# Mixed products regrouped, diagonal blocks last, and new static orders in an eight-core graph kernel

**Profiler page.** The page is one execution under the profiler, slowest core; times in us unless marked ns, Lnnn a source line. Parts: engine busy times, 40 slices in busy tenths (PEclk is TensorE's granted clock), DMA queues, the critical chain, the costliest instruction groups (busy, mean ns, idle before and its releaser), DMA issues.

```text
span 283.6 us, 7390 instructions; the slowest of 8 cores (279.5 to 283.6 us)
## 1 busy us (share of the span) xinstructions
PE 265.4 (94%) x2611; PEld 169.4 (60%) x2611; DVE 243.7 (86%) x675; ACT 180.6 (64%) x432; POOL 175.6 (62%) x218
## 2 busy tenths in 40 slices
PE   6899999999999999999999999979999979999870
PEld 2555667757776656666675765656756545566540
DVE  2899999979888988998999999767967999879786
ACT  1546999999999876969279699953323621334300
POOL 4699995057939999369626359698653432415563
PEclk9999999999999999999999999997999999999995
DMA  6991005005195803293901529958400250002333
GB/s 154 320 295 48 2 6 165 2 15 191 41 284 185 186 2 74 39 127 62 146 7 37 113 59 161 84 39 124 139 1 2 48 101 3 0 0 60 77 125 111
DMA packets 51716, 25.77 MB, mean 91 GB/s; under 512 B 43104, under 2 KB 49504, under 8 KB 51552
## 3 DMA queue, kind: packets, MB, share of 16 engines
q1 hardware_dynamic: 50528, 23.86, 39.3%
q10 hardware_dynamic: 1152, 1.45, 2.0%
HBM read 13.24 MB, written 1.57 MB: 52 GB/s over the span
## 4 chain that ended last, share of the span: by engine, by line
PE 82%; DVE 6%; DMA 4%; POOL 3%; issue 2%; ACT 1%; SPq 0%; DVEq 0%; ACTq 0%
PE ps L558 35%; PE ps L564 15%; PE ps L659 11%; PE ps L632 7%; PE ps L674 6%; PE ps L619 5%; DMA wt<-nat 2%; DMA x_res<-in_x 2%; PE ps L607 1%; PE ps L683 1%; PE ps L625 1%; DVE xn L897 1%; DVE ln_st L872 1%; POOL wd L536 1%; DVE xn L893 1%
## 5 line engine op out<-in xcount | busy, mean ns | idle before, releaser
L703 ACT ACTIVATE sp<-sp,neg_max 128x512 f32<-128x512 f32 x96 | 69.2, 727 | 7.1 <-DVE neg_max L841 6.9
L558 PE MATMUL ps<-w,ht 128*128 128x384 f16 x432 | 73.5, 326 | 0.0
L841 DVE CUSTOM_DVE_ANT_0 sp<-ps,maskb 128x512 f32<-128x512 f32 x96 | 63.5, 685 | 6.6 <-PE ps L674 2.9
L558 PEld LDWEIGHTS ps<-w,ht 128*128 128x128 f16 x432 | 42.0, 98 | 26.8 <-issue 0.6
L1123 POOL TENSOR_TENSOR w<-hf,w 128x384 f16<-128x384 f32 x32 | 31.0, 974 | 37.5 <-ACT w L794 37.3
L564 PE MATMUL ps<-ident,sp 128*128 128x128 f32 x288 | 39.1, 280 | 0.0
L564 PEld LDWEIGHTS ps<-ident,sp 128*128 128x128 f32 x288 | 32.3, 142 | 7.0 <-issue 3.5
L719 ACT ACTIVATE pt<-ps 128x512 f32<-128x512 f32 x58 | 32.7, 600 | 1.8 <-PE ps L564 1.5
L1127 POOL TENSOR_TENSOR nat<-sp,nat 128x512 f16<-128x512 f32 x24 | 27.6, 1167 | 8.3 <-ACT nat L710 8.3
L659 PE MATMUL ps<-w,wt 128*128 128x384 f16 x144 | 27.0, 333 | 0.6 <-issue 0.5
L769 ACT ACTIVATE ht<-ps 128x384 f16<-128x384 f32 x16 | 7.5, 490 | 28.1 <-PE ps L564 28.1
(11 more groups left out here) (100 smaller groups left out, 508.3 us busy)
## 6 DMA issues: line engine op xcount, KB each, us to landing
u_sb<-in_weights SPq DMA_DIRECT2D x4, 576.0 KB, 6.4
adj_mix<-in_adj SPq DMA_DIRECT2D x2, 1024.0 KB, 7.5
row_t<-in_rows SPq DMA_DIRECT2D x1, 1920.0 KB, 12.1
adj_mix<-in_weights SPq DMA_DIRECT2D x3, 576.0 KB, 5.1
out<-x_res SPq DMA_DIRECT2D x8, 192.0 KB, 2.1
maskb<-in_adj SPq DMA_DIRECT2D x4, 256.0 KB, 11.8
maskb<-in_adj ACTq DMA_DIRECT2D x4, 256.0 KB, 2.8
pt<-in_weights SPq DMA_DIRECT2D x2, 384.0 KB, 10.6
```

The lines of the kernel that those rows point to most:

```text
L558: last = nc.tensor.matmul(dst, left(c, a), right(c, b), start=(n == 0), stop=(n == len(terms) - 1))
L703: nc.scalar.activation(sp[:, r, :], sp[:, r, :], ACT.Exp, bias=neg_max[:, n:n + 1], scale=-1.0, accum_out=z_att[:, n:n + 1]).then_inc(expe ...
L841: nc.vector.tensor_tensor_reduce(sp[:, r, :], ps[:, SCORE_BANKS[n % G], :], maskb[:, t, :], -SCORE_SCALE, BIG, ALU.add, ALU.min, neg_max[: ...
```

**Timings so far.**

| quantity | value |
|---|---|
| time, median of 3 runs | 284.44 us (282.79 to 285.14) |
| span of the profiled execution, slowest core | 283.6 us |
| spans of the 8 cores | 279.5 to 283.6 us |
| TensorE matmul busy | 265.4 us (94%) |
| VectorE busy | 243.7 us (86%) |
| ScalarE busy | 180.6 us (64%) |
| GpSimd busy | 175.6 us (62%) |

**Task.**

```python
h = relu(layernorm(x))
scores = q @ k.T / sqrt(32) + beta * adj        # 12 heads of 32
scores = where(adj > 0, scores, -9e15)
x = x + softmax(scores) @ v
h = relu(layernorm(x))
for layer in range(2):
    a = softmax(h @ h.T / sqrt(384)) * adj
    attn = a / (a.sum(-1) + 1e-10)
    hl, hs, hr = h @ wl.T + bl, h @ ws.T + bs, h @ wr.T + br
    ctx = (attn * upper) @ hl + diag(attn)[:, None] * hs + (attn * lower) @ hr
    h = relu(layernorm(ctx) * g + b)
x = x + h
```

**Patch.** Four things change. The 12 mixed products of a layer are no longer taken tile by tile with all three matrices each: matrices 0 and 1 of all tiles come first, then matrix 2 of all tiles. A context product takes its off-diagonal blocks first, and waits for the cut diagonal block only ahead of its last two terms. Waits for a PSUM bank are for its last reader alone (for a score bank, the masking of its own last block; for a `tu` bank, the one engine that took it). And the slots, lags and the rule for banks are replaced by written lists, one for each engine, that now also hold scores (`sc`), masking (`ms`) and exponentials (`xp`); every engine's order and the bank of every piece is new.

```diff
+def product_of(k):
+    layer, n = divmod(k, MATS * T)
+    return (layer, n // 2, n % 2) if n < 2 * T else (layer, n - 2 * T, 2)
...
-put("pr", 1, 119.21, 120.38, 120.38, 120.81, 120.81, 124.01, 127.51, 129.5, 129.5, 129.5, 132.15, 146.01,
...
+PE_ORDER = """
...
+    tu.1.38-39 sc.1.11 ot.1.7 pr.0.23 cx.0.4-5 pv.1.8-9 tu.1.44 ot.1.8-9 cx.0.6-7 tu.1.45-47 xt.1.0 pv.1.10-11
+    xt.1.1 pr.1.0 ot.1.10-11 pr.1.1-3 xt.1.2-3 pr.1.4 u.1.0-3 pr.1.5-11 cx.1.0-2 xt.1.4 cx.1.3 xt.1.5 pr.1.12-13
+    xt.1.6 pr.1.14 xt.1.7 pr.1.15 u.1.4-7 pr.1.16-23 cx.1.4-7
+"""
...
+DVE_ORDER = """
...
+    pr.1.23 ex.1.7 wd.1.5 wt.1.7 cx.1.4 la.1.12 cx.1.5 lb.1.12 la.1.13 cx.1.6 la.1.14 lb.1.13 cx.1.7 la.1.15
+    lb.1.14 fo.1.1-2 lb.1.15 fo.1.3
+"""
...
                 if before == "scores":
-                    pe.wait_ge(masked, B * UNITS)
+                    pe.wait_ge(masked, B * UNITS - G + SCORE_BANKS.index(bank) + 1)
                 elif before and before[0] == "tu":
-                    wait_taken(pe, before[1], before[2])
+                    vector = taken_by_vector(before[1], before[2])
+                    pe.wait_ge(pt_ready[vector], takes(before[1], before[2], vector))
...
                 elif kind == "pr":
-                    layer, t, mat = k // (MATS * T), k % (MATS * T) // MATS, k % MATS
+                    layer, t, mat = product_of(k)
...
                     wait_input(pe, "wt", b, k)
-                    wait_both(pe, wd_ready, POOL_BLOCKS, PER["wt"], b, k)
                     pe.wait_ge(pr_lo, 2 * T * (LAYERS * b + layer + 1))
-                    terms = [(side, c) for c in range(T) for side in range(2)
-                             if c == t or (c > t and side == 0) or (c < t and side == 1)]
+                    terms = [(int(c < t), c) for c in range(T) if c != t] + [(0, t), (1, t)]
                     n = 0
                     for side, c in terms:
+                        if (side, c) == (0, t):
+                            wait_both(pe, wd_ready, POOL_BLOCKS, PER["wt"], b, k)
...
-            for n in SLOT_RANGE:
-                if 0 <= n + AHEAD < B * UNITS and (n + AHEAD) % G == 0:
-                    group_scores(*divmod(n + AHEAD, UNITS))
-                for late in range(2):
-                    for s in ORDER["pe"].get((n, bool(late)), ()):
-                        piece(*s)
+            for s in ORDER["pe"]:
+                piece(*s)
```

More of the change, by code:

```diff
@@ L87 @@
 SCORE_BANKS, SIDE_BANKS = (0, 1, 4, 5), (2, 3, 6, 7)
-AHEAD = 2
-EXP_AHEAD = 0
 WARM_FIRST, WARM_TURNS, WARM_FOLD = 12, (0, 2, 7, 3), 4
[L99 to L158, removed]
-put("pr", 1, 119.21, 120.38, 120.38, 120.81, 120.81, 124.01, 127.51, 129.5, 129.5, 129.5, 132.15, 146.01,
-    173.39, 176.98, 177.5, 178.96, 191.44, 198.09, 199.15, 210.2, 210.5, 215.02, 243.92, 254.98)
@@ L161 @@
[L161 to L175, removed]
[11 rows of a table removed]
-}
-HELD = {"cx": 0.85, "h1": 1.73, "ot": 1.11, "pr": 1.49, "pv": 0.99, "qk": 2.31, "tu": 1.19, "u": 0.91, "v": 1.04, "wt": 6.43, "xt": 1.84}
@@ L193, in lag @@
[L193 to L207, removed]
-    return out
-def place_banks():
[L213 to L222, removed]
-    return table
@@ L226, in free_from, with listed @@
[L226 to L230, removed]
+def listed(text):
+    out = []
+    for token in text.split():
+        kind, b, span = token.split(".")
+        first, _, last = span.partition("-")
+        out += [(kind, int(b), k) for k in range(int(first), int(last or first) + 1)]
+    return out
+PE_ORDER = """
+    h1.0.0-3 qk.0.0-2 v.0.0 sc.0.0 v.0.1 qk.0.3 sc.0.1 tu.0.0-2 qk.0.4 tu.0.3 sc.0.2 v.0.2 tu.0.4-7 v.0.3 sc.0.3
+    tu.0.8-11 pv.0.0-1 sc.0.4 tu.0.12 ot.0.0 tu.0.13 qk.0.5 pv.0.2 sc.0.5 ot.0.1-2 tu.0.14-19 h1.1.0-1 pv.0.3
+    tu.0.20 h1.1.2-3 pv.0.4 sc.0.6 tu.0.21 ot.0.3 qk.1.0 tu.0.22-23 sc.0.7 tu.0.24-25 qk.1.1 tu.0.26 pv.0.5
+    tu.0.27 sc.0.8 tu.0.28-31 qk.1.2 ot.0.4-5 sc.0.9 tu.0.32-33 pv.0.6-7 tu.0.34 sc.0.10 ot.0.6 tu.0.35-38
+    qk.1.3 ot.0.7 tu.0.39-40 sc.0.11 pv.0.8-9 tu.0.41-42 ot.0.8 v.1.0 tu.0.43-44 ot.0.9 sc.1.0 pv.0.10
+    tu.0.45-47 v.1.1 ot.0.10 pv.0.11 sc.1.1 ot.0.11 v.1.2 qk.1.4 xt.0.0 qk.1.5 v.1.3 sc.1.2 tu.1.4-5 pr.0.0-1
+    xt.0.1-3 tu.1.6 sc.1.3 tu.1.7 u.0.0-2 pr.0.2-3 u.0.3 tu.1.12 pr.0.4 pv.1.0-1 sc.1.4 pr.0.5 tu.1.13-14
+    pr.0.6-8 tu.1.15 pr.0.9-11 sc.1.5 pv.1.2 ot.1.0-1 cx.0.0-1 ot.1.2 sc.1.6 tu.1.20 cx.0.2-3 xt.0.4 pv.1.3-4
+    tu.1.21-23 pr.0.12 xt.0.5-6 sc.1.7 xt.0.7 pr.0.13 u.0.4-5 ot.1.3 u.0.6 sc.1.8 tu.1.28 u.0.7 ot.1.4 pv.1.5
+    tu.1.29 pr.0.14 tu.1.30-31 pr.0.15-16 pv.1.6-7 sc.1.9 ot.1.5-6 pr.0.17-20 tu.1.36-37 sc.1.10 pr.0.21-22
+    tu.1.38-39 sc.1.11 ot.1.7 pr.0.23 cx.0.4-5 pv.1.8-9 tu.1.44 ot.1.8-9 cx.0.6-7 tu.1.45-47 xt.1.0 pv.1.10-11
+    xt.1.1 pr.1.0 ot.1.10-11 pr.1.1-3 xt.1.2-3 pr.1.4 u.1.0-3 pr.1.5-11 cx.1.0-2 xt.1.4 cx.1.3 xt.1.5 pr.1.12-13
+    xt.1.6 pr.1.14 xt.1.7 pr.1.15 u.1.4-7 pr.1.16-23 cx.1.4-7
@@ new lines @@
+"""
+PE_BANKS = """
+    23672367 23726726 37267367 23672362 37263726 37263276 32736237 62673267 32732732 73627367 32736237 27327323
+    26732637 26372637 62376237 37623762 63726372 63726376 32763276 32763236 73273623 72637276 32372601 37245601
+    37245601 37264052 61370452 61370452 61370452 63107452 6310
+"""
+ACT_ORDER = """
+    wm.0.0 h1.0.0-2 wm.0.1 h1.0.3 co.0.0 wr.0.0 qk.0.0-1 wr.0.1 qk.0.2 wm.0.3 xp.0.0-2 qk.0.3 tu.0.0-1 xp.0.3
+    tu.0.2 xp.0.4 qk.0.4 xp.0.5-7 tu.0.3 tu.0.5 xp.0.8-11 tu.0.6 tu.0.8-9 xp.0.12-13 tu.0.10-11 pv.0.0-1
+    xp.0.14-17 qk.0.5 tu.0.12 pv.0.2 xp.0.18-19 tu.0.14 tu.0.16-17 xp.0.20 h1.1.0-1 xp.0.21 pv.0.3 tu.0.20
+    h1.1.2-3 wm.0.5 xp.0.22 pv.0.4 xp.0.23-25 qk.1.0 tu.0.21 xp.0.26 tu.0.22 xp.0.27-28 tu.0.24-25 qk.1.1
+    xp.0.29 pv.0.5 xp.0.30-31 tu.0.27-30 xp.0.32-35 mm.1.0 tu.0.32 xp.0.36 tu.0.33 qk.1.2 pv.0.6-7 tu.0.34
+    xp.0.37-38 tu.0.36-38 xp.0.39-40 qk.1.3 mm.1.1 xp.0.41-42 mm.1.2 pv.0.8-9 tu.0.40-41 xp.0.43-44 tu.0.42-43
+    xp.0.45-47 pv.0.10 tu.0.45 xp.1.0 tu.0.46-47 tu.1.0 wm.0.8 pv.0.11 xp.1.1 tu.1.1 xp.1.2-3 tu.1.2 xp.1.4
+    tu.1.3 qk.1.4-5 xt.0.0 xp.1.5-6 mm.1.3 tu.1.5 xp.1.7-9 xt.0.1-3 xp.1.10 pr.0.0 xp.1.11 pr.0.1 vs.1.0-1
+    tu.1.6 tu.1.8-10 xp.1.12-13 tu.1.11 xp.1.14 vs.1.2-3 ex.0.0-3 pv.1.0 xp.1.15 pr.0.2 pv.1.1 pr.0.3 tu.1.12
+    wt.0.0 tu.1.13-14 pr.0.4-5 xp.1.16 wt.0.1 tu.1.15-16 pr.0.6 wt.0.2-3 xp.1.17 tu.1.17 pr.0.7 xp.1.18-20
+    tu.1.18 pv.1.2 tu.1.19-20 xp.1.21-24 xt.0.4 xp.1.25 pv.1.3-4 xp.1.26 tu.1.21-25 xt.0.5-7 tu.1.26 xp.1.27-28
+    tu.1.27 xp.1.29-31 pr.0.12-13 xp.1.32 ex.0.4-5 tu.1.28-29 pv.1.5 ex.0.6 tu.1.30-32 wt.0.4 xp.1.33 pr.0.14-15
+    wt.0.5 pv.1.6 xp.1.34 pr.0.16 ex.0.7 pv.1.7 xp.1.35 tu.1.33-35 pr.0.17-18 wt.0.6 xp.1.36-38 tu.1.36 wt.0.7
+    pr.0.19 xp.1.39 tu.1.37 xp.1.40-41 tu.1.38-41 xp.1.42-43 tu.1.42-43 xp.1.44-46 pv.1.8-9 tu.1.44 xp.1.47
+    fo.0.1 tu.1.45-47 xt.1.0-1 pv.1.10-11 fo.0.2-3 xt.1.2 pr.1.0 xt.1.3 pr.1.1-4 ex.1.0-1 wt.1.0-1 pr.1.5-6
+    ex.1.2-3 pr.1.7 wt.1.2-3 xt.1.4-7 pr.1.12-15 ex.1.4-5 wt.1.4-5 pr.1.16 ex.1.6-7 pr.1.17-18 wt.1.6 pr.1.19
+    wt.1.7 fo.1.0
@@ new lines @@
+"""
+DVE_ORDER = """
+    la.0.0-3 lb.0.0-2 wm.0.0 h1.0.0 lb.0.3 wm.0.1 h1.0.1-3 wr.0.0 la.1.0-1 qk.0.0 la.1.2 qk.0.1 wr.0.1 v.0.0
+    ms.0.0-3 la.1.3 v.0.1 qk.0.2 ms.0.4-6 lb.1.0 ms.0.7 qk.0.3-4 ms.0.8-9 v.0.2 ms.0.10 lb.1.1 ms.0.11 tu.0.4
+    tu.0.7 v.0.3 ms.0.12-15 wm.0.4 lb.1.2-3 ot.0.0 ms.0.16-19 tu.0.13 qk.0.5 ot.0.1-2 tu.0.15 ms.0.20 tu.0.18
+    ms.0.21 tu.0.19 h1.1.0-1 ms.0.22-23 h1.1.2-3 ms.0.24-25 ot.0.3 ms.0.26-27 qk.1.0 tu.0.23 ms.0.28-29 wm.0.6
+    ms.0.30-31 tu.0.26 qk.1.1 ms.0.32-35 tu.0.31 ot.0.4-5 ms.0.36-39 wm.0.7 ot.0.6 qk.1.2 tu.0.35 ms.0.40-43
+    ot.0.7 tu.0.39 qk.1.3 ms.0.44-45 mk.1.1 ot.0.8 ms.0.46-47 ot.0.9 tu.0.44 la.0.4 ms.1.0-3 la.0.5 ot.0.10
+    v.1.0-1 la.0.6 lb.0.4 ot.0.11 v.1.2 ms.1.4-6 la.0.7 lb.0.5 ms.1.7 lb.0.6 qk.1.4-5 xt.0.0 v.1.3 lb.0.7 tu.1.4
+    ms.1.8-10 pr.0.0-1 ms.1.11 xt.0.1-3 tu.1.7 ms.1.12-13 u.0.0-1 ms.1.14-15 u.0.2 pr.0.2-3 u.0.3 ex.0.0-2
+    pr.0.4-5 ms.1.16-19 pr.0.6 ex.0.3 wt.0.0-1 pr.0.7-10 wt.0.2-3 pr.0.11 ms.1.20-22 ot.1.0-1 ms.1.23 cx.0.0
+    la.0.8 wd.0.2 cx.0.1 la.0.9 ot.1.2 ms.1.24-25 wd.0.3 lb.0.8 cx.0.2 lb.0.9 cx.0.3 la.0.10-11 ms.1.26 xt.0.4
+    ms.1.27 lb.0.10-11 pr.0.12 xt.0.5-7 ms.1.28-30 pr.0.13 u.0.4 ms.1.31 u.0.5 ot.1.3 u.0.6 ms.1.32-33 ot.1.4
+    u.0.7 ex.0.4-6 pr.0.14-15 wt.0.4 ms.1.34-35 pr.0.16 wt.0.5 ot.1.5-6 ex.0.7 pr.0.17-18 ms.1.36-39 wt.0.6
+    pr.0.19-20 ms.1.40-43 wt.0.7 pr.0.21-22 ms.1.44-45 ot.1.7 pr.0.23 cx.0.4 ms.1.46-47 la.0.12 cx.0.5 la.0.13
+    lb.0.12 ot.1.8-9 fo.0.0 la.1.4 lb.0.13 cx.0.6 lb.1.4 la.1.5 cx.0.7 la.0.14-15 lb.1.5 xt.1.0 lb.0.14-15
+    ot.1.10 xt.1.1 ot.1.11 la.1.6 pr.1.0 la.1.7 lb.1.6-7 xt.1.2-3 pr.1.1-3 u.1.0 pr.1.4 u.1.1-3 ex.1.0-1 wt.1.0
+    pr.1.5 wt.1.1 pr.1.6-8 ex.1.2 pr.1.9-10 wt.1.2 wd.1.0 ex.1.3 pr.1.11 wd.1.1 wt.1.3 cx.1.0 la.1.8 cx.1.1
+    lb.1.8 la.1.9 wd.1.3 cx.1.2 xt.1.4 lb.1.9 la.1.10 cx.1.3 la.1.11 lb.1.10 xt.1.5 lb.1.11 pr.1.12-13 xt.1.6-7
```

(84 more changed lines are left out.)

**Outcome.** The kernel now needs 1.1% more time.

| quantity | before | after |
|---|---|---|
| time, median | 284.22 us (282.79 to 285.14, 4 runs) | 287.54 us (286.54 to 288.66, 4 runs) |
| ratio after / before | | 1.0112, 95% interval 1.0079 to 1.0146 |
| span of the profiled execution, slowest core | 283.6 us | 284.8 us |
| spans of the 8 cores in it | 279.5 to 283.6 us | 278.9 to 284.8 us |
| TensorE / VectorE busy | 265.4 / 243.7 us | 264.3 / 241.8 us |

The change made the kernel slower by 1.1%; faster by about 3 us had been forecast. The device time stands 1.7 us above the span of the slowest core (286.54 us for the 284.8 us here), and the profiled execution after is the fastest of its four, so the two spans show only part of the 3.3 us.

A forecast was written before the change was run, and what follows sets the result against it. TensorE was taken to bound the kernel (265.4 of 283.6 us busy). 2.6 us from mixed-product waits, about 1.5 from the transpose wait, less 0.5 at the tail and 0.6 for new gaps: 3.0 off 284.4, thus 281.4 us, range 278.3 to 285.5.

The forecast's parts named there:

- All the gain must come out of the gaps after 180 us and all the risk out of new gaps: Whole kernel: TensorE's matrix work is untouched; gain only from gaps after 180 us, risk from new gaps in an order without any.
- The waits of 1.7 and 0.9 us ahead of the late layers' first context products: Last two layers: TensorE's waits for GpSimd's low half of the mixed products should vanish, gaining 2.6 us.
- The wait of the attention output's transpose for ScalarE's copy: After 180 us, slowest core and one other: 2.1 us wait plus clock dip may go; half share, about 1.5 us gain.
- Less 0.5 us at the tail: Behind the last matmul: VectorE's chain gets one more sum after its last take, losing perhaps 0.5 us of TensorE's gain.
- About 0.6 us for small new gaps: New TensorE order, no place named: small new gaps were to take about 0.6 us off the gain.
- The strongest way to the other side: Up to 180 us: out-of-step releasers open three 1 to 2 us gaps with clock dips, 288 us; slower by over 1%: 0.14.

**Why the prediction was wrong.**

**The main cause of the outcome: two loads collide.** The new list of the DMA queue of SyncE issues graph 0's 1 MB adjacency near 95 us instead of 78 us, behind two transposes that wait for ScalarE and GpSimd; the new list of ScalarE issues graph 1's last 256 KB mask tile at 97.5 us instead of 91.0 us. The mask then lands in 6.0 to 8.6 us instead of 2.8 to 3.9, GpSimd, VectorE and TensorE wait for it in turn, and TensorE stands still for up to 2.7 us. With the mask load alone issued earlier the kernel took 284.65 us (ratio to before 1.0017), with the adjacency load alone issued earlier the ratio was 1.0019; the change stands at 1.0112. Either removes the collision, and with it nearly all of the loss. (That the 3 us of the forecast were not gained either is another matter, and comes from the second gap, from 185 to 215 us.) The page "DMA: Bandwidth & Descriptors" of the Trainium skill, section "Queues, rings and completion order", says that the queues of SyncE and ScalarE are rings on the same 16 DMA engines, which alternate between them packet by packet. That the two queues are no separate paths, the traces bear out: 2.7 us for the mask without the larger load (2.6 to 4.2 over the cores), 6.0 to 8.6 us beside it. An estimate by that page, of about twice 2.7 us, lies below this; transposes were in flight as well.

Point by point:

- **"All the gain must come out of the gaps after 180 us and all the risk out of new gaps": right.** TensorE is still busy 264.3 us. What was gained and lost was gaps and the clock behind them.
- **The waits of 1.7 and 0.9 us ahead of the late layers' first context products would vanish: right.** No wait of a context product for GpSimd's low halves is left on any core, and idle time from 215 to 262 us fell from 3.1 to 0.9 us.
- **The wait of the attention output's transpose for ScalarE's copy, 2.1 us and a clock dip of about 2 us, counted at half: right in its place, wrong in its sign.** (Half of the two is 2.05 us, not the 1.5 us of the sum.) The wait at `ot` is 0.6 us on the slowest core. But the same 30 us, 185 to 215, went from a mean of 0.8 us idle to 3.3 us. TensorE now finishes graph 0's context products before graph 1's last turns and then waits while graph 1's first norm is made; that this order of its own is the cause is not shown. The 2.5 us more take back the 2.2 us of idle time that the late layers gained.
- **"Less 0.5 us at the tail", lost to VectorE's chain behind the last matmul: wrong.** From the last context terms to VectorE's last sum it is 6.19 us, 0.6 us less than before.
- **"About 0.6 us for small new gaps": the step that failed.** The mean core got 1.0 us of idle time at the late mask and 2.5 us more at the end of the attention. A granted clock below full speed can come on top: on core 3, which waited longest for the mask, it was 0.66 and 0.77 in the two 3 us stretches behind the gap, and a gap of 2.7 us cost 4.3 us. At the mask it did not come on the other seven cores (cores 4 and 7 had a lower clock from 185 to 215 us). The core that ended last had none at either place; it had 1.7 us of gap at the mask and 4.9 us of idle time from 185 to 215 us. And the time is that of the slowest of eight cores: over all executions it lost 3.4 us where a mean core lost 1.9 us.
- **"The strongest way to the other side", a releaser out of step among the ScalarE, VectorE and GpSimd orders and banks, three gaps of 1 to 2 us with a clock dip behind each, 288 us:** near in size, at 287.5 us, and right that new orders open gaps, but not in kind. Up to 180 us there is one such gap and not three, its releaser is a load on a DMA queue, and only one core of eight had a dip behind it; that the sum comes so close is luck. Slower by over 1% was given a chance of 0.14. Nothing in the rows of before said that the new lists would keep the two loads apart; the new lists show it, though (the adjacency load behind graph 1's first two transposes by DMA, the last mask load behind the seventh exponential of graph 1), and their places were not compared with the times at which the kernel before issued them.

A first theory after the result, that the new orders alone lose and the regrouping alone saves, did not hold as put: the regrouping in the old orders took 293.5 us, since those are timed for three matrices per tile. New lists without the regrouping were not tried.

**What stays open.** With the collision gone the kernel is level with before, not 3 us faster, because 3.4 us of idle time stand at 185 to 215 us. Giving TensorE graph 0's last context product and two attention outputs to bridge it left 3.8 us idle and a ratio of 1.0205 against 1.0112; the wait passed from ScalarE's copy to VectorE's normed rows. Serving graph 1's norm first on VectorE, GpSimd and ScalarE left the time where it was (1.0014 against 1.0017). Why the kernel before has only 0.8 us there is not shown. The likeliest cause that the traces show is one more load: graph 1's 1 MB adjacency is issued at 175.6 us instead of 195.9, ahead of the DMAs that turn graph 0's last attention weights, for which GpSimd then waits 3.8 to 6.7 us instead of 0.6 to 2.7. No kernel with that load put back was run, nor one with the full old order of VectorE at this place. The exact bank waits and the diagonal blocks last were not run by themselves.

**What to carry to other kernels.**

When static orders are replaced as a whole, compare the issue time of every DMA with its time before, not just the engines' orders: a load whose issue slips by 6 us may be harmless, and a second large load that slips into the same microseconds made it two to three times as long here. A matrix engine that is 94% busy has no slack to absorb it, and where eight cores must all finish, a gap counts with its worst core and with the clock behind it. A gain of a wait late in the program is safe only if no earlier stage paid for it, so sum the idle time by stretch before and after, over all cores.
